# Score products of an attention kernel on half of TensorE's rows, alternating between the halves

### What is the reference?

```python
def _L0_attn_ref(x, qkv_w, qkv_b, out_w, out_b):
    HEADS = 16
    HEAD_DIM = EMBED // HEADS          # 16
    qkv = (jnp.einsum('bne,fe->bnf', x, qkv_w) + qkv_b).reshape(b, n, 3, HEADS, HEAD_DIM)
    q, k, v = (qkv[:, :, 0], qkv[:, :, 1], qkv[:, :, 2])
    scores = jnp.einsum('bnhd,bmhd->bhnm', q, k) / jnp.sqrt(jnp.float32(HEAD_DIM))
    attn = jax.nn.softmax(scores, axis=-1)
    out = jnp.einsum('bhnm,bmhd->bnhd', attn, v).reshape(b, n, EMBED)
    return jnp.einsum('bne,fe->bnf', out, out_w) + out_b

h = _L0_tok_ref(x, ...)
h = h + _L0_attn_ref(_layernorm(h), ...)
h = h + _L0_ffn_ref(_layernorm(h), ...)
```

### Which lines change?

Each stack now uses all 128 partitions as two halves of 64 rows. A group's heads 0 and 1 lie in the lower half and 2 and 3 in the upper, and in each half two heads lie side by side in the free dimension. A head's 16 dimensions take every fourth row (rows `slot::4`, slots 0 to 2), and the fourth of them (row 3 for the high part, 35 for the low part, within a half) holds the maxima. The stacks have one slot per group. Both score products contract over one half of 64 rows (before: 80 and 98), and the order of the heads makes neighbouring score products use different halves. To put the dimensions in that order, query and key weights are permuted on the chip at the start (GpSimd and VectorE, 8 operations on the columns of queries and keys and two on those of values, instead of two), and the bias by four DMAs instead of one. Because a maximum row now lies within the rows that `scores_for_max` contracts over, `clear_max` zeroes it by a small DMA after a group's last `scoresT_block`.

```diff
-MAXROW = 96
-STK = MAXROW + 2
-SLOTS = 3
+HALF = P // 2
+MAXROW = 3
...
-        k_stack = sb("k_stack", [P, SLOTS, GH * T], F32R)
-        q_stack = sb("q_stack", [P, SLOTS, GH * T], F32R)
+        k_stack = sb("k_stack", [P, NG, 2 * T], F32R)
+        q_stack = sb("q_stack", [P, NG, 2 * T], F32R)
...
+        def max_column(n):
+            return n % 2 * (MG // 2) + n % MG // 2
+        def max_head(n):
+            return max_column(n) // NT
+        def step_head(s, i):
+            return (i + 1 + LEAD + 5 * min(s, 3)) % 2 * 2 + i // 2
+        def rows_of(head):
+            return slice(HALF * (head // 2), HALF * (head // 2 + 1))
+        def stack_at(head):
+            return T * (head % 2)
+        def stack_count(b, ahead=0):
+            return b * 112 + (ahead * 112 + 96)
...
+        def as_loaded(k, half):
+            return wstage[:, 1024 + 3 * D * k:1024 + 3 * D * k + 2 * D]\
+                .rearrange("p (g d h r) -> p g d h r", g=2 * NG, h=2, r=2)[:, :, :, half, :]
+        def as_used(c, k, half):
+            return wqkvT[c][:, k, 0:2 * D]\
+                .rearrange("p (g h d r) -> p g h d r", g=2 * NG, h=2, r=2)[:, :, half, :, :]
...
-                    sp.dma_start(f32(k_stack[HD * slot:HD * (slot + 1), g % SLOTS, :]),
+                    sp.dma_start(f32(k_stack[slot::4, g, :]),
                                  f32(qk[part][GR * (g % 2):GR * (g % 2 + 1), 0, :])).then_inc(stack_in[g], 16)
...
-                    sp.dma_start(f32(q_stack[HD * slot:HD * (slot + 1), g % SLOTS, :]),
+                    sp.dma_start(f32(q_stack[slot::4, g, :]),
...
-                    sp.dma_start(f32(q_stack[MAXROW + part:MAXROW + part + 1, g % SLOTS, :]),
+                    sp.dma_start(f32(q_stack[MAXROW + 32 * part::HALF, g, :]),
                                  f32(neg_max[part][:, g % 2, :])).then_inc(max_in[g], 16)
...
+            def clear_max(wait, g):
+                wait("scoresT", MG * (g + 1))
+                sp.dma_start(f32(q_stack[MAXROW::32, g, :]), f32(q_stack[MAXROW + 4::32, g, :]))\
+                    .then_inc(stack_in[g], 16)
...
+                if n == QK_SPLIT:
+                    for k in range(ND):
+                        for half in range(2):
+                            pool.tensor_scalar(as_used(0, k, half), as_loaded(k, half), 1.0, 0.0, ALU.mult, ALU.add)\
+                                .then_inc(qk_split, 1)
...
-            act.activation(q_stack[0:MAXROW, :, :].rearrange("p s n -> p (s n)"),
-                           iota_free[0:MAXROW, 0:1].broadcast_to([MAXROW, SLOTS * GH * T]), ACT.Copy)\
+            act.activation(q_stack[:, :, :].rearrange("p s n -> p (s n)"),
+                           iota_free[:, 0:1].broadcast_to([P, NG * 2 * T]), ACT.Copy)\
...
-                at = T * hd
-                pe.matmul(bank[max_bank(n, first)], q_stack[0:80, g % SLOTS, at + P * i:at + P * (i + 1)],
-                          k_stack[0:80, g % SLOTS, at:at + T], start=True, stop=True).then_inc(S["scores"], 1)
+                at, half = stack_at(hd), rows_of(hd)
+                pe.matmul(bank[max_bank(n, first)], q_stack[half, g, at + P * i:at + P * (i + 1)],
+                          k_stack[half, g, at:at + T], start=True, stop=True).then_inc(S["scores"], 1)
...
-                    pe.matmul(bank[scoresT_bank(n)], k_stack[0:STK, g % SLOTS, T * i + P * kb:T * i + P * (kb + 1)],
-                              q_stack[0:STK, g % SLOTS, T * i:T * (i + 1)], start=True, stop=True)\
+                    at, half = stack_at(step_head(s, i)), rows_of(step_head(s, i))
+                    pe.matmul(bank[scoresT_bank(n)], k_stack[half, g, at + P * kb:at + P * (kb + 1)],
+                              q_stack[half, g, at:at + T], start=True, stop=True)\
                         .then_inc(S["scoresT"], 1)
```

More of the change, by code:

```diff
@@ L199, in tower_kernel @@
         consts = sem("consts")
-        split_h, split_l = sem("split_h"), sem("split_l")
+        split_h, split_l, qk_split = sem("split_h"), sem("split_l"), sem("qk_split")
         g_made, g_split_h = sem("g_made"), sem("g_split_h")
@@ L227, in seq_waits, with value_weights @@
             return wait
+        def as_loaded(k, half):
[4 more added lines that the diff above has]
+                .rearrange("p (g h d r) -> p g h d r", g=2 * NG, h=2, r=2)[:, :, half, :, :]
+        def value_weights(t):
+            return t.rearrange("p (k n) -> p k n", k=ND)[:, :, 2 * D:3 * D]
+        QK_SPLIT = 2
         SPLITS = [(toep, 0, T, 0), (wvT, T, ND * D, 0), (wqkvT, 1024, ND * 3 * D, 1), (woT, 2560, ND * D, 1)]
@@ L247, in _ @@
                          A["woT"].rearrange("(k p) n -> p k n", p=P)).then_inc(w_loaded[1], 16)
-            sp.dma_start(qk_bias[:, :], A["qk_bias"]).then_inc(small_loaded, 16)
+            for g in range(2):
+                for half in range(2):
+                    at = GR * g + 2 * HD * half
+                    sp.dma_start(qk_bias[at:at + 2 * HD, :],
+                                 bass.AP(A["qk_bias"].tensor, 4 * (GR * g + 2 * half), [[16, HD], [4, 2], [1, 4]]))\
+                        .then_inc(small_loaded, 16)
             sp.dma_start(v_bias[:, :], A["v_bias"].partition_broadcast(P)).then_inc(small_loaded, 16)
@@ L289, in stack_max, with stacks @@
                 for part in range(2):
-                    sp.dma_start(f32(q_stack[MAXROW + part:MAXROW + part + 1, g % SLOTS, :]),
+                    sp.dma_start(f32(q_stack[MAXROW + 32 * part::HALF, g, :]),
                                  f32(neg_max[part][:, g % 2, :])).then_inc(max_in[g], 16)
-            def first_stacks(wait):
+            def clear_max(wait, g):
+                wait("scoresT", MG * (g + 1))
+                sp.dma_start(f32(q_stack[MAXROW::32, g, :]), f32(q_stack[MAXROW + 4::32, g, :]))\
+                    .then_inc(stack_in[g], 16)
+            def stacks(wait):
                 for g in range(2):
@@ L298, in first_stacks @@
                 stack_max(wait, 0)
-                k_rows(wait, 2)
-                q_rows(wait, 2)
-            first_stacks(seq_waits(sp, 0))
+                for g in range(2, NG):
+                    k_rows(wait, g)
+                    q_rows(wait, g)
+            stacks(seq_waits(sp, 0))
             def sequence(b, more):
                 wait = seq_waits(sp, b)
[L308 to L313, removed]
+                for g in range(1, NG):
+                    stack_max(wait, g)
+                    if more:
+                        clear_max(wait, g - 1)
                 if more:
+                    clear_max(wait, NG - 1)
                     wait("pv_done", STEPS)
                     sp.dma_start(idx_row, A["idx"][b + 2].partition_broadcast(P)).then_inc(idx_in, 16)
-                    first_stacks(seq_waits(sp, b, 1))
+                    stacks(seq_waits(sp, b, 1))
                 for i in range(0, NT, 1 if more else 2):
@@ L357, in _ @@
                 pool.wait_ge(w_loaded[load], 32)
+                if n == QK_SPLIT:
+                    for k in range(ND):
+                        for half in range(2):
+                            pool.tensor_scalar(as_used(0, k, half), as_loaded(k, half), 1.0, 0.0, ALU.mult, ALU.add)\
+                                .then_inc(qk_split, 1)
+                    pool.tensor_scalar(value_weights(flat(dst[0])), value_weights(wstage[:, at:at + width]), 1.0, 0.0,
+                                       ALU.mult, ALU.add).then_inc(split_h, 1)
+                    continue
                 pool.tensor_scalar(flat(dst[0]), wstage[:, at:at + width], 1.0, 0.0, ALU.mult, ALU.add)\
                     .then_inc(split_h, 1)
-            pool.wait_ge(small_loaded, 16 * 6)
+            pool.wait_ge(small_loaded, 16 * 9)
             def inverse_std(wait, norm, part, first, last):
@@ L462, in first_used @@
                 for g in (0, 1):
-                    act.wait_ge(stack_in[g], b * 96 + 96)
+                    act.wait_ge(stack_in[g], stack_count(b))
             first = seq_waits(act, 0)
@@ L476, in _ @@
                 att_high(first, k, ATT_FIRST)
-            act.activation(k_stack[0:STK, :, :].rearrange("p s n -> p (s n)"),
-                           minus_half[0:STK, 0:1].broadcast_to([STK, SLOTS * GH * T]), ACT.Copy, scale=-2.0)\
+            act.activation(k_stack[:, :, :].rearrange("p s n -> p (s n)"),
+                           minus_half[:, 0:1].broadcast_to([P, NG * 2 * T]), ACT.Copy, scale=-2.0)\
                 .then_inc(stacks_set, 1)
@@ L481, in _ @@
                 tok_turned_high(first, j)
-            act.wait_ge(small_loaded, 16 * 6)
+            act.wait_ge(small_loaded, 16 * 9)
             for n in range(2):
@@ L508, in sequence @@
                             wait("pv_done", s - PROBS + 1)
-                        act.activation(probs_ring[:, s % PROBS, i, :], bank[scoresT_bank(n)], ACT.Exp,
+                        act.activation(probs_ring[:, s % PROBS, step_head(s, i), :], bank[scoresT_bank(n)], ACT.Exp,
```

(24 more changed lines are left out.)

### Where does the old version spend its time?

How to read it: one execution, slowest core, us unless ns; L and a number is a source line. 1 busy time by engine, 2 the same in 40 slices (tenths; PEclk the granted TensorE clock), 3 DMA queues, 4 the chain that set the end, 5 groups by cost and what they waited for, 6 DMA issues and landing times.

```text
span 491.2 us, 8285 instructions
## 1 busy us (share of the span) xinstructions
PE 469.4 (96%) x2665; PEld 329.3 (67%) x2665; DVE 335.5 (68%) x727; ACT 275.2 (56%) x502; POOL 62.8 (13%) x88
## 2 busy tenths in 40 slices
PE   4989899999999999999999999999999999998995
PEld 2967644675878854575878855575878855535784
DVE  3674998745877888745877887745877888715624
ACT  6556266775354476675354377675354377684441
POOL 3118100000300320000300320000300320001200
PEclk9889999999999999999999999999999999999999
DMA  8509024000440234000440234000350144000001
GB/s 220 198 4 126 24 43 67 3 2 23 81 50 0 46 64 65 1 1 21 76 52 0 40 69 65 1 1 21 72 56 0 35 75 66 3 1 1 0 1 43
DMA packets 14836, 21.12 MB, mean 43 GB/s; under 512 B 3168, under 2 KB 7136, under 8 KB 14816
## 3 DMA queue, kind: packets, MB, share of 16 engines
q1 hardware_dynamic: 14528, 20.61, 23.7%
q10 hardware_dynamic: 288, 0.26, 0.2%
HBM read 5.92 MB, written 2.10 MB: 16 GB/s over the span
## 4 chain that ended last, share of the span: by engine, by line
PE 86%; DVE 6%; ACT 3%; issue 3%; DMA 1%; DVEq 0%; SPq 0%; POOL 0%
PE bank L1166 13%; PE bank L1155 13%; PE bank L1077 11%; PE bank L1350 10%; PE bank L1339 10%; PE bank L953 8%; PE bank L1058 5%; DVE row_max L704 4%; PE bank L977 3%; PE bank L1254 2%; PE bank L993 2%; PE bank L971 2%; PE bank L1182 1%; PE bank L1041 1%; PE bank L1345 1%
## 5 line engine op out<-in xcount | busy, mean ns | idle before, releaser
L704 DVE TENSOR_REDUCE row_max<-bank 128x1 f32<-128x512 f32 x256 | 163.0, 684 | 46.9 <-PE bank L1077 45.7
L509 ACT ACTIVATE probs<-bank 128x512 f32<-128x512 f32 x256 | 138.1, 604 | 69.2 <-PE bank L1155 68.6
L1077 PE MATMUL bank<-k_stack,q_stack 80*128 80x512 f32 x256 | 105.0, 416 | 2.0 <-DVE row_max L704 1.0
L1155 PE MATMUL bank<-q_stack,k_stack 98*128 98x512 f32 x256 | 99.4, 426 | 0.5 <-ACT probs L509 0.2
L1155 PEld LDWEIGHTS bank<-q_stack,k_stack 98*128 98x128 f32 x256 | 45.4, 189 | 57.9 <-ACT probs L509 38.9
L1166 PE MATMUL bank<-probs,v_ext 128*32 128x512 f32 x512 | 68.2, 605 | 0.7 <-ACT probs L509 0.7
L1077 PEld LDWEIGHTS bank<-k_stack,q_stack 80*128 80x128 f32 x256 | 48.0, 188 | 23.8 <-DVE row_max L704 16.2
L1350 PE MATMUL bank<-w_h,hot 128*128 128x272 f32 x256 | 57.1, 289 | 0.0
L1350 PEld LDWEIGHTS bank<-w_h,hot 128*128 128x128 f32 x256 | 43.6, 189 | 1.2 <-ACT hot L547 0.9
L365 POOL TENSOR_TENSOR rstd<-var_eps,minus_half 128x2 f32<-128x2 f32 x16 | 11.7, 731 | 249.1 <-DVE var_eps L655 249.1
L1350 PE MATMUL bank<-w_l,hot 128*128 128x272 f32 x128 | 37.0, 289 | 0.0
(11 more groups left out here) (178 smaller groups left out, 768.5 us busy)
## 6 DMA issues: line engine op xcount, KB each, us to landing
k_stack<-qk_h SPq DMA_DIRECT2D x32, 128.0 KB, 3.9
q_stack<-qk_h SPq DMA_DIRECT2D x32, 128.0 KB, 5.0
k_stack<-qk_l SPq DMA_DIRECT2D x16, 128.0 KB, 4.4
q_stack<-qk_l SPq DMA_DIRECT2D x16, 128.0 KB, 5.3
out_dram<-h SPq DMA_DIRECT2D x14, 128.0 KB, 3.8
probs<-in_idx_dram SPq DMA_DIRECT2D x5, 256.0 KB, 3.2
probs<-in_wqkvT_dram SPq DMA_DIRECT2D x1, 768.0 KB, 7.4
probs<-in_w2T_dram SPq DMA_DIRECT2D x1, 768.0 KB, 7.9
```

The lines of the kernel that those rows point to most:

```text
L509: act.activation(probs_ring[:, s % PROBS, i, :], bank[scoresT_bank(n)], ACT.Exp, scale=float(HD) ** -0.5).then_inc(S["exped"], 1)
L704: dve.reduce_max(row_max[:, g % 2, at:at + 1], bank[max_bank(n, first)], axis=AX.X)\
L1077: pe.matmul(bank[max_bank(n, first)], q_stack[0:80, g % SLOTS, at + P * i:at + P * (i + 1)], k_stack[0:80, g % SLOTS, at:at + T], start=Tr ...
L1155: pe.matmul(bank[scoresT_bank(n)], k_stack[0:STK, g % SLOTS, T * i + P * kb:T * i + P * (kb + 1)], q_stack[0:STK, g % SLOTS, T * i:T * (i ...
```

### How long did it take before?

| | |
|---|---|
| median of 3 runs | 493.62 us (490.69 to 494.01) |
| profiled execution, its own time | 492.92 us |
| span of its profile | 491.2 us |
| TensorE busy (matmul) | 469.4 us, 96% |
| TensorE busy (weight load) | 329.3 us, 67% |
| VectorE busy | 335.5 us, 68% |
| ScalarE busy | 275.2 us, 56% |
| GpSimd busy | 62.8 us, 13% |
| granted TensorE clock of the core | 0.991 |

### What did the forecast say?

The prediction took TensorE to bound the kernel nearly everywhere, with the stages of alternating maxima and exponentials becoming VectorE-bound. It summed 493.6 - 18 + 10 + 1 = about 487 us, range 474 to 501.

### What happened to the run time?

Slower: a run takes 5.7% more time than it did.

| | before | after |
|---|---|---|
| median | 492.24 us (4 runs, 490.69 to 494.01) | 521.67 us (4 runs, 519.82 to 522.87) |
| ratio | | 1.0566, 95% interval 1.0517 to 1.0615 |
| profiled execution, its own time | 492.92 us | 519.82 us |
| span of its profile | 491.2 us | 518.1 us |
| granted TensorE clock | 0.991 | 0.975 |

The kernel is 29 us slower. The page after: the chain of waits by engine, and the groups of the maxima (VectorE's row maxima) and of the two score products. The columns of a group are, behind its name and shapes: busy time in us, mean duration in ns, and the idle time in us ahead of it with what ended it.

A forecast was written before the change was run, and what follows sets the result against it.

The forecast's parts named there:

- gain from pairing: Stages where maxima and exponentials alternate: neighbouring score products run side by side, saving 4 to 5 us per sequence, 18 over four.
- loss at layout changes: 60 score products standing alone in three FFN stretches pay for changing the array's layout: about 10 us, 15 at most.
- one-time work: Stack fills, permuted weight split, DMAs to other partitions and clears of the maximum rows: taken as +1 us.
- the price of a round trip: Changing the array's layout and back, estimated at 0.25 us from the score product after value products plus the entry.
- FFN, full: The FFN stretch, TensorE busy 111.7 of 113 us, where 20 score products in each of three stretches find no partner.
- VectorE's 2.74: Four maxima of an alternating stage, 4 x 0.684 = 2.74 us on VectorE, claimed to become the stage's bound.
- The 2.3 us for TensorE's part: What halved pairs were to leave of TensorE's 3.07 us in an alternating stage: about 2.3 us.
- the later stages: Stages after the alternating ones: exponent pairs between whole-array products save about what two layout changes cost, nothing gained.
- The strongest way to slower: Round trips cost 0.35 us, also in late stages; VectorE hides half the saving: about 500 us; slower by over 1%: 0.26.

### Why was the prediction wrong?

The forecast was 487 us (474 to 501), a gain from pairing (18 us) larger than the loss at layout changes (10) and the one-time work (1). Measured were 521.67, against 492.24 before. The forecast was a kernel 7 us faster, the two profiles show one 26.9 us slower. Of these 34 us about 16 are missing because the gain came out smaller, 11.5 because the lone products cost more, and some 6 because other lone products were not counted. In what follows a lone product is a score product (`scores_for_max`) that stands alone among products on all rows; an attention's first ten stages hold the paired score products, and a plain one of them has four `scoresT_block` alternating with four `scores_for_max`, then eight value products, and nothing else.

**Main cause.** A product on half the array's rows between products on all rows costs TensorE 0.36 us more, and the change makes 20 such lone products in each of three FFN stretches, one more behind each, and 21 in the first sequence. With this alone put into the kernel before (64 instead of 80 rows for those products), it took 524.01 us beside 492.84, with FFN stretches of 30.95 us as in the changed kernel (23.78 before); with all rows given back to those products alone in the changed kernel, it took 495.19 us beside 492.84, with FFN stretches of 23.64 us. The Trainium skill, "TensorEngine Tiling (Array Packing)", section Key Properties, states that a change of tiling mode, other than a change of tile, drains TensorE. This case's traces agree: 0.43 us between starts where 0.24 stood, and the weights of the lone product and of the one behind it loaded only when their matmul starts, where they were loaded one product ahead.

**The step that failed in the loss: the price of a round trip.** The prediction named this loss, priced it at 0.25 us and at most 15 us, and expected about 10. It is 7.17 us per FFN stretch and 21.5 in all. The 0.25 us came from the change between value and exponent products, counting the late start on one side (0.34 instead of 0.24 us) and a guess for the other. A lone product pays three times: in the one looked at, 0.09 us on the product ahead, 0.19 itself, 0.10 on the product behind it. Nor was there a reason to discount 15 to 10, when the change reads rows 0 to 63 or 64 to 127 for each of them. The row that was read as "FFN, full" (111.7 of 113 us) is half attention; the FFN stretch itself is 23.78 us long, and TensorE is busy throughout it.

**Places that were left out.** The first sequence's 21 lone products alternate with products that only keep TensorE busy and with products of the next sequence's token layer, all on 128 rows. They were counted nowhere; their stretch grew by 6.3 us (15.25 to 21.57), 0.30 each. The three lone products behind the FFN stretches were not counted either; they lie in a stretch that grew by 1.4 us in all.

**The step that failed in the gain: 18 us predicted, 6.8 at full clock, 1.8 in fact.** Pairs do run side by side: two products start within 0.01 us, the next two 0.23 us later as forecast, and with all heads in one half, where they can't, a plain stage takes 3.04 us instead of 2.76 at full clock. The 18 us did not follow from the forecast's own figures: a stage of 3.07 us that falls to VectorE's 2.74 gains 0.33, which is 3.3 us over ten stages and 13 in four sequences, not 4 to 5 and 18. (The 2.3 us for TensorE's part does not come out either: 3.07 less 0.92 is 2.15.) 2.76 is about what was predicted for a plain stage, but by luck, as VectorE does not set it: with each row maximum taken over half the columns, 0.42 instead of 0.685 us, it stays 2.76. By the timeline its length is a chain through three PSUM banks, an exponential and the value products behind it; the run that was to show this, with the value products moved ahead of the fourth `scoresT_block`, left it open. The prediction counted a stage's four maxima as 4 x 0.684 = 2.74 us, but they start 0.60 us apart, so four need 2.4. And only four of the ten stages are plain, and won 0.1 to 0.3 us each: the second of the ten was bound by VectorE already (busy 4.08 of 4.08 us before; 4.07 us long in the changed kernel, 3.05 with the shorter maxima), and the others, with transposes or more maxima, won 0.1 to 0.2 us. So it is 1.7 us per sequence where 4 to 5 were claimed, and the busy share of VectorE over the whole stretch (27.6 of 34.8 us) hid that it was full in some stages and slack in others.

**The clock was not thought of.** TensorE ran at 1.2 GHz (granted 0.5) for 10.2, 6.8 and 6.8 us at the start of the first, third and fourth attention, where the kernel before kept 2.4 GHz. Ahead of the fall in the third TensorE had been busy for 12.9 of 13.3 us. I estimate that this cost about 4.9 us: the ten stages took 33.20 and 33.06 us in the third and fourth sequence, 31.18 in the second, which had the full 2.4 GHz, and 33.35 in the first, 2.2 us more than in the second, where the kernel before has 1.2 us between the two. That is most of the gain of 6.8. With all score products on the same half of the rows, the clock fell for 27 to 31 us at a time, though TensorE was busy throughout.

**What was right.** It was expected that in the later stages, where pairs of `scoresT_block` stand between products on the whole array, pairing gains about what the layout changes cost: 21.29 us before, 21.59 after, 23.51 with the pairs taken away. The one-time work was taken as 1 us and was no matter: from its first matmul to the first `scores_for_max` product TensorE took 41.21 us before and 39.53 after. That is no gain either, as this start scatters, with half-clock stretches of 3.4 us in some executions (two of them in the profile of before, none in that of after): three kernels with the stacks of before took 39.49 to 41.21 us, five with the new stacks 39.53 to 41.45.

The strongest way to slower that was named had the dearer round trip right (0.35 us) and a gain of half the size, where a tenth was left; the later stages, which it had slower too, lost only 0.7 us in all. Its 500 us did not follow from its own figures: 60 x 0.35 = 21 us of loss, 9 of gain and 1 of one-time work make about 507, above the range, without anything for the late stages.

### What carries over to other kernels?

Using half of the array's rows pays only where the products come in unbroken runs with partners in the other half. Count the lone ones first, at 0.36 us for each round trip between full-row products (512 columns, full clock; 0.30 in the first sequence); 84 of them outweighed what 428 others could win by partners. A short contraction padded beyond 64 rows can keep a lone product in the layout of its neighbours: the kernel before did so with 80 rows for 48 rows of data, at no cost in stream (0.23 to 0.24 us with 80, 98 or 64 rows). Before claiming time for a stretch, look at its stages one by one, as an average busy share mixes stages with different limits; and add up a rival's own figures before setting the range.

### What did the runs show of the hardware?

- A product on 64 rows alternating with products on 128 rows: twenty of them lengthened a stretch from 23.78 us to between 30.92 and 30.95 us, in six stretches of two kernels, 0.36 us each.
- A row maximum of 128x512 takes 0.68 us on VectorE, but eight of them 4.86 us, 0.61 each.
- Two products on different halves of the rows start within 0.01 us; the next pair follows 0.23 us later, or 0.34 where the first pair stands behind value products.
- The granted clock fell to half while TensorE was busy without a break: 30.70 us busy in 30.70 us at granted 0.50, when all score products used the same half of the rows. In the second sequence of that same run the same work ran at full clock, so it is not settled what decides it.
- With pairs, the stretches at half clock came near the start of the attention, in the stages in which VectorE is busiest. The rows show the first 11.5 us of the third attention (granted clock 0.71) and the first 10.8 of the second (1.00), with the clock behind the five engines' busy times (TensorE, its weight load, VectorE, ScalarE, GpSimd):

```profile
302.60:314.10 11.50, 11.03 (x45) 4.28 (x44) 9.18 (x16) 7.37 (x15) 2.79 (x4) 0.71 0.33 87
185.20:196.00 10.80, 9.78 (x51) 4.07 (x50) 9.95 (x17) 7.78 (x17) 2.80 (x4) 1.00 0.35 92
```

Row maxima over half the columns left only the first sequence's, which shrank from 10.2 to 6.8 us. With the lone products given all rows again, all four attentions had one. No run separates, in the paired kernel, the waits of TensorE from the smaller number of rows; where no two products could pair it fell without any waits.
